# Adaptive gates folded into the weights, the residual added straight from the bank, a narrower last projection, and a new order of steps

### What is the reference?

```python
sh_msa, sc_msa, g_msa, sh_mlp, sc_mlp, g_mlp = jnp.split(jax.nn.silu(c) @ W_ada + b_ada, 6, axis=-1)
h = norm(x) * (1 + sc_msa) + sh_msa
q, k, v = split_heads(h @ W_qkv + b_qkv)              # layers 1 and 3 also normalise q and k by head
o = softmax(q @ k.T * HD ** -0.5) @ v
x = x + g_msa * (merge_heads(o) @ W_proj + b_proj)
h = norm(x) * (1 + sc_mlp) + sh_mlp
x = x + g_mlp * (gelu(h @ W_fc1 + b_fc1) @ W_fc2 + b_fc2)
# layer 2 in place of the last line:
x = x + g_mlp * sum(cw[:, e] * (gelu(h @ w1[e] + b1[e]) @ w2[e] + b2[e]) for e in range(4))
```

### Which lines change?

Both gates of a layer are multiplied into `W_proj` and `W_fc2` (with their bias rows) once, by three GpSimd instructions a layer, behind the layer's last `split_q`; those of the last layer follow behind those of layer 2. The first `proj` of a layer waits for all three. VectorE then adds the residual to the product straight from PSUM; the separate `add` step goes, and in layer 2 the residual enters with the first expert. In the last layer the three tiles without queries project to keys and values alone (288 columns for 432). `PARTS` and `HEAD_START` change, and with them the order on all engines.

```diff
@@ -140,22 +140,22 @@
     "out_copy": (("ACT", 0.53),), "turn_out": (("PE", 0.95), ("DVE", 0.5)),
     "turn_early": (("PE", 0.95), ("DVE", 0.25)), "turn_late": (("PE", 0.95), ("DVE", 1.2)),
     "share": (("DVE", 0.53), ("ACT", 0.11)), "scale_early": (("DVE", 0.3),),
-    "oT": (("PE", 0.45), ("ACT", 0.35)), "proj": (("PE", 0.56), ("DVE", 0.62)),
+    "oT": (("PE", 0.45), ("ACT", 0.35)), "proj": (("PE", 0.56), ("DVE", 0.22)),
     "logits": (("PE", 0.77), ("DVE", 0.28), ("ACT", 0.2)), "route": (("DVE", 1.83),),
     "fc1_last": (("PE", 0.38), ("ACT", 0.19)), "fc1_a": (("PE", 0.9),), "fc1_b": (("PE", 0.9), ("ACT", 0.51)),
-    "fc2_a": (("PE", 0.78),), "fc2": (("PE", 0.5), ("DVE", 0.26)), "add": (("DVE", 0.26),),
+    "fc2_a": (("PE", 0.78),), "fc2": (("PE", 0.5), ("DVE", 0.26)),
 }
 INPUTS_AT = {("qkv", 0, 0): 9.0, **{("var", 0, t, 0): 7.2 for t in range(NT)}}
 for l, at in enumerate((8.5, 15.0, 22.0, 95.0)):
     INPUTS_AT |= {("mods", l, 0): at, ("mods", l, 1): at + 2.0 * (l == 0)}
 
 HEAD_START = {
-    "gate": -4.8, "fc1_last": -8.7, "fc2": 2.4, "pv": -38.1, "oT": -15.6, "max_split": 0.5, "xT": -23.4,
-    "split_k": -21.7, "table": 12.8, "pv_one": -33.3, "head_var": -13.6, "max_rows": 30.2, "rows_q": 6.8,
-    "fc1_b": 32.8, "rows_k": -30.0, "turn_early": -25.4, "add": -6.0, "turn_max": -5.6, "exp": -5.7, "route":
-    -4.0, "scale_early": -5.2, "qkv_tail": 3.1, "turn_k": -30.7, "split_q": 24.1, "proj": -22.3, "share": 0.9,
-    "turn_late": 25.1, "pv_two": -23.8, "mods": -0.4, "out_copy": 0.2, "xn": 26.7, "head_rstd_q": 0.2, "qkv":
-    -4.7, "turn_out": 26.5, "turn_q": -44.0,
+    "gate": -4.8, "fc2": 15.5, "pv": -14.9, "max_split": 7.5, "xT": -6.3, "split_k": -21.0, "table": 16.6,
+    "pv_one": -4.8, "head_var": 3.5, "max_rows": 22.7, "rows_q": -0.5, "fc1_b": 27.5, "turn_early": -35.2,
+    "exp": 18.0, "route": -5.8, "qkv_tail": -5.0, "turn_k": -17.6, "split_q": 8.8, "proj": 2.7, "share": 110.0,
+    "turn_late": 1.0, "pv_two": 30.9, "mods": -0.5, "turn_out": 16.3, "turn_q": -11.6, "max_early": -0.3,
+    "fc1_a": 47.7, "var": 38.3, "max_late": -22.7, "heads_k": 33.5, "pv_three": -24.8, "max": 6.5,
+    "head_rstd_q": -14.6, "turn_max": -0.5, "qkv": -1.7, "xn": 17.2, "rows_k": 7.9, "oT": -3.9, "logits": 1.1,
 }
 HOPS = {
     "PE": {"ACT": 0.2, "DVE": 0.2, "SP": 0.2},
...
@@ -255,7 +255,7 @@
     def chain_post(l, t):
 
         put(("oT", l, t), last(turning(l, t, LATE)), following("proj", (("proj", l, t), "PE")))
-        w = put(("proj", l, t), last(("oT", l, t)), last(("mods", l, 0)), following("add", last(("add", l, t))))
+        w = put(("proj", l, t), last(("oT", l, t)), following("add", last(("fc2", l, t, experts(l) - 1))))
         w = norm(l, t, 1, w)
         also((("xT", l, t, 1), "PE"), following("read", (("fc1_b", l, t, experts(l) - 1), "PE")))
         if l == MOE:
...
@@ -269,7 +269,7 @@
             put(("fc2_a", *s), last(("fc1_b", *s)), last(("fc1_last", *s)), following("fc2_a", (("fc2", *s), "PE")),
                 last(("route", l, t)) if l == MOE else None)
             last_fc2 = put(("fc2", *s), (("fc2_a", *s), "PE"))
-        return put(("add", l, t), last_fc2, last(("mods", l, 1)))
+        return last_fc2
 
     for l in range(LAYERS):
         for i in range(2):
...
@@ -735,7 +734,7 @@
                         sp.wait_ge(key_psum, use(KEY_BANKS, "exp", l, t, g, EARLY - 1) + 1)
                     parts, rows = q_parts[:, heads], queries_with_max(l, t, heads)
                 sp.dma_start_transpose(rows, parts.rearrange("p h c -> p (h c)")).then_inc(rows_landed[n % LANDS], 16)
-            sp.wait_ge(x_stored, no("add", LAST, 0) + 1)
+            sp.wait_ge(dve_read, use(DVE_BANK, "fc2_a", LAST, 0, 0) + 1)
             sp.dma_start(out, X[:, 0]).then_inc(out_stored, 16)
             sp.wait_ge(out_stored, 16)
 
...
@@ -887,7 +886,7 @@
                               use(DVE_BANK, *turning(l, step[2], LATE)) + 1, step)
                 if kind == "proj":
                     if step[2] == 0:
-                        pe.wait_ge(w_in[l], 16 * {MOE: 2 * NT, LAST: 2}.get(l, 1))
+                        pe.wait_ge(gates_folded, l + 1)
                         pe.wait_ge(pool_presets, 1)
                     take(DVE_BANK, dve_read, *step)
                     warm(ps[:, DVEB], step)
...
@@ -939,9 +938,12 @@
                         pe.wait_ge(qkv_in[l], 48)
                         pe.wait_ge(qkv_scaled, l + 1)
                     pe.wait_ge(act_read, use(ACT_BANK, "xT", *step[1:], 0) + 1)
-                    pe.matmul(ps[:, WIDE, 0:3 * C], hT[:, 0], w["qkv"], start=True, stop=False)
+                    cols = slice(0 if with_queries(l, step[2]) else C, 3 * C)
+                    pe.matmul(ps[:, WIDE, cols], hT[:, 0], w["qkv"][:, cols], start=True, stop=False)
                 if kind == "qkv_tail":
-                    pe.matmul(ps[:, WIDE, 0:3 * C], hT_tail[:, 0], w["qkv_tail"], start=False, stop=True).then_inc(qkv_psum, 1)
+                    cols = slice(0 if with_queries(l, step[2]) else C, 3 * C)
+                    pe.matmul(ps[:, WIDE, cols], hT_tail[:, 0], w["qkv_tail"][:, cols], start=False,
+                              stop=True).then_inc(qkv_psum, 1)
 
         @block.scalar
         def _(act):
...
@@ -1190,9 +1192,7 @@
                 if kind == "proj":
                     t = step[2]
                     dve.wait_ge(proj_psum, no(*step) + 1)
-                    dve.wait_ge(act_read, use(ACT_BANK, "mods", l, 0) + 1)
-                    from_bank(dve.tensor_tensor(tmp[:], ps[:, DVEB, 0:C], gate[:, l, 0], ALU.mult), *step)
-                    link(dve.tensor_tensor(xa[:], X[:, t], tmp[:], ALU.add))
+                    from_bank(dve.tensor_tensor(xa[:], ps[:, DVEB, 0:C], X[:, t], ALU.add), *step)
                 if kind == "var":
                     t, after = step[2:]
                     x = xa[:] if after else X[:, t]
...
@@ -1248,20 +1248,15 @@
                     dve.wait_ge(mlp_psum, no(*step) + 1)
                     o = ps[:, DVEB, 0:C]
                     if l != MOE:
-                        dve.wait_ge(act_read, use(ACT_BANK, "mods", l, 1) + 1)
-                        from_bank(dve.tensor_tensor(tmp[:], o, gate[:, l, 1], ALU.mult), "fc2_a", *step[1:])
+                        dve.tensor_tensor(X[:, step[2]], o, xa[:], ALU.add).then_inc(dve_read, 1)
+                        dve.wait_ge(dve_read, use(DVE_BANK, "fc2_a", *step[1:]) + 1)
                     elif e == 0:
-                        from_bank(dve.tensor_scalar(acc[:], o, cw[:, 0:1], None, ALU.mult), "fc2_a", *step[1:])
+                        from_bank(dve.scalar_tensor_tensor(out=acc[:], in0=o, scalar=cw[:, 0:1], in1=xa[:],
+                                                           op0=ALU.mult, op1=ALU.add), "fc2_a", *step[1:])
                     else:
-                        from_bank(dve.scalar_tensor_tensor(out=acc[:], in0=o, scalar=cw[:, e:e + 1], in1=acc[:],
+                        from_bank(dve.scalar_tensor_tensor(out=acc[:] if e < NE - 1 else X[:, step[2]], in0=o,
+                                                           scalar=cw[:, e:e + 1], in1=acc[:],
                                                            op0=ALU.mult, op1=ALU.add), "fc2_a", *step[1:])
-                if kind == "add":
-                    t = step[2]
-                    if l == MOE:
-                        dve.wait_ge(act_read, use(ACT_BANK, "mods", l, 1) + 1)
-                        link(dve.tensor_tensor(tmp[:], acc[:], gate[:, l, 1], ALU.mult))
-                    dve.tensor_tensor(X[:, t], xa[:], tmp[:], ALU.add).then_inc(x_stored, 1)
-                    dve.wait_ge(x_stored, no(*step) + 1)
                 if kind == "head_var":
                     f = 0 if with_queries(l, step[2]) else H
                     dve.wait_ge(qk_squared, no(*step) + 1)
...
@@ -1330,6 +1325,18 @@
                     link(pool.memset(earlier[:, e, e:NE], 0.0))
                 signal(pool.memset(earlier[:, 0], 0.0), pool_presets, 1)
 
+            def fold_gates(l):
+
+                pool.wait_ge(w_in[l], 16 * {MOE: 2 * NT, LAST: 2}.get(l, 1))
+                pool.wait_ge(qkv_in[l], 48)
+                pool.wait_ge(act_read, max(use(ACT_BANK, "mods", l, i) for i in range(2)) + 1)
+                w, e = W[l], experts(l)
+                pool.tensor_tensor(w["proj"], w["proj"], gate[:, l, 0], ALU.mult)
+                pool.tensor_tensor(w["proj_tail"], w["proj_tail"], gate[:, l, 0], ALU.mult)
+                deep = w["w2"].rearrange("p e c n -> p (e c) n")
+                signal(pool.tensor_tensor(deep, deep, gate[:, l, 1].unsqueeze(1).broadcast_to([P, e * FC, C]), ALU.mult),
+                       gates_folded, l + 1)
+
             for step in order["POOL"]:
                 kind, l = step[0], step[1]
                 if kind == "var":
...
@@ -1361,6 +1368,11 @@
                     signal(pool.memset(W[MOE]["tail"][:], 0.0), tails_cleared, 3)
                     load_qkv(pool, MOE)
```

(8 more changed lines are left out.)

### What does the profiler show before the change?

One profiled execution on the slowest core, in us unless ns is written; L12 is line 12 of the kernel. 1 busy time (PEld: TensorE's weight loads), 2 busy tenths in 40 slices (PEclk: granted clock), 3 DMA queues, 4 the chain that ended last, 5 costly groups with the idle time before them and its releaser, 6 DMA issues.

```text
span 447.9 us, 11645 instructions; the slowest of 8 cores (444.3 to 447.9 us)
## 1 busy us (share of the span) xinstructions
PE 394.6 (88%) x4586; PEld 295.3 (66%) x4586; DVE 299.3 (67%) x904; ACT 275.3 (61%) x533; POOL 109.9 (25%) x127
## 2 busy tenths in 40 slices
PE   3697899999988888999998888899799998796985
PEld 3364665767766465676776665588568888694764
DVE  7379899798365789969743888963874444417741
ACT  1256577679754486686985387697673853624652
POOL 5155400116386480001240220000007020301100
PEclk9999699999999899999999999999999999999999
DMA  7500101325021021312110001210310000000000
GB/s 184 164 1 1 39 13 39 62 34 85 27 62 32 30 91 15 38 35 60 36 36 1 0 1 15 38 26 1 30 20 12 16 1 1 0 1 1 3 1 7
DMA packets 23071, 14.11 MB, mean 31 GB/s; under 512 B 20503, under 2 KB 21669, under 8 KB 23002
## 3 DMA queue, kind: packets, MB, share of 16 engines
q1 hardware_dynamic: 21770, 8.68, 10.3%
q0 software_dynamic: 1248, 4.69, 3.8%
HBM read 8.57 MB, written 0.07 MB: 19 GB/s over the span
## 4 chain that ended last, share of the span: by engine, by line
PE 58%; DVE 24%; ACT 8%; issue 4%; DMA 4%; POOL 2%; ACTq 0%; DVEq 0%; SPq 0%; POOLq 0%
DVE mx L1140 10%; PE ps L785 9%; PE ps L872 8%; PE ps L786 7%; PE ps L856 7%; PE ps L931 6%; PE ps L822 6%; PE ps L762 4%; DMA q_rows<-q_parts 4%; PE ps L944 3%; PE ps L942 3%; PE ps L838 2%; DVE q_parts L1154 2%; DVE mx L1136 2%; DVE q_parts L1155 1%
## 5 line engine op out<-in xcount | busy, mean ns | idle before, releaser
L964 ACT ACTIVATE probs<-ps 128x512 f32<-128x512 f32 x208 | 117.0, 593 | 45.2 <-PE ps L856 40.9
L1140 DVE TENSOR_REDUCE mx<-ps 128x1 f32<-128x512 f32 (+1 forms) x208 | 126.7, 643 | 19.7 <-PE ps L822 18.9
L822 PE MATMUL ps<-k_rows,q_rows 96*128 96x512 bf16 (+1 forms) x208 | 73.2, 376 | 8.8 <-DVE mx L1140 7.0
L1338 POOL TENSOR_TENSOR rstd<-var,half 128x1 f32<-128x1 f32 x29 | 16.1, 556 | 235.9 <-DVE var L1207 198.1
L872 PE MATMUL ps<-probs,v_unit 128*10 128x128 f32 x1664 | 58.9, 276 | 0.3 <-ACT probs L964 0.3
L856 PE MATMUL ps<-q_rows,k_rows 128*128 128x128 bf16 x576 | 50.9, 220 | 4.8 <-DMA q_rows<-q_parts 3.7
L785 PE MATMUL ps<-hT,main 128*128 128x128 f32 (+1 forms) x250 | 51.5, 288 | 2.5 <-ACT hT_tail L986 1.4
L856 PEld LDWEIGHTS ps<-q_rows,k_rows 128*128 128x128 bf16 x576 | 38.6, 98 | 20.6 <-ACT probs L964 6.8
L1343 POOL TENSOR_TENSOR hrstd<-hvar,half 128x16 f32<-128x16 f32 x13 | 38.2, 2936 | 48.9 <-DVE hvar L1272 32.6
L786 PE MATMUL ps<-hT_tail,tail 128*128 128x128 f32 (+1 forms) x250 | 48.2, 275 | 0.0
L872 PEld LDWEIGHTS ps<-probs,v_unit 128*10 128x10 f32 x1664 | 39.2, 92 | 10.7 <-issue 3.5
(11 more groups left out here) (181 smaller groups left out, 633.4 us busy)
## 6 DMA issues: line engine op xcount, KB each, us to landing
main<-in_main SPq DMA_DIRECT2D x2, 720.0 KB, 7.7
main<-in_main POOLq DMA_DIRECT2D x4, 333.5 KB, 3.3
main<-in_main POOLq DMA_DIRECT2D x4, 333.0 KB, 3.7
ada<-in_ada SPq DMA_DIRECT2D x6, 216.0 KB, 4.8
main<-in_main POOLq DMA_DIRECT2D x2, 360.0 KB, 3.8
q_rows<-q_parts SPq DMA_TRANSPOSE x36, 2.5
main<-in_main SPq DMA_DIRECT2D x2, 216.0 KB
main<-in_main POOLq DMA_DIRECT2D x2, 216.0 KB, 3.7
```

The source lines that it names most:

```text
L822: pe.matmul(bank[:, 0:width], q_rows[0:MROW, h, tile_cols(t)], keys[0:MROW, h, 0:width], start=True, stop=True).then_inc(max_psum, 1)
L964: act.activation(flat(probs[:, n % RING]), ps[:, KEYB + bank % 2], ACT.Exp).then_inc(key_read, 1)
L1140: dve.tensor_reduce(mx[:, t, part, step[3]:step[3] + 1], scores[:, 0:width], AX.X, ALU.max).then_inc(max_read, 1)
```

### How long did it take before?

| what | value |
|---|---|
| median of three timed runs | 452.73 us |
| profiled execution, its own time | 450.26 us |
| span of the slowest core in it | 447.9 us (cores 444.3 to 447.9) |
| TensorE matmuls busy | 394.6 us (88%) |
| VectorE busy | 299.3 us (67%) |
| ScalarE busy | 275.3 us (61%) |
| GpSimd busy | 109.9 us (25%) |
| chain that ended last, by engine | PE 58%, DVE 24%, ACT 8%, issue 4%, DMA 4%, POOL 2% |

### Did it help?

The edit cost 1.2% of the run time.

The change made the kernel slower: 457.05 us median (456.17 to 457.71, four runs) against 451.93 us for the kernel before timed beside it, ratio 1.0119 with a 95% interval of 1.0094 to 1.0143.

A forecast was written before the change was run, and what follows sets the result against it. TensorE was taken to carry 58% of the chain that ended last, VectorE 24%. Gains of 2.6 + 1.6 + 1.1 + 1 = 6.3 us gave 446.4 us, range 438.5 to 453.5 us.

The forecast's parts named there:

- I count nothing for it: GpSimd's added weight multiplications, estimated 2.2 us an ordinary layer and 6.8 us the expert layer, cost nothing while attention goes on.
- 2.6 + 1.6 + 1.1 = 5.3 us: VectorE work exposed at four layer ends 2.6 us, a quarter of its remaining 6.5 us 1.6, narrower last projection 1.1.
- 9.1 counted: VectorE time removed from proj, fc2 and expert-tile multiplications and adds: 3.9 + 2.7 + 2.5 us.
- The gain of 1 us for the new order: New order on all engines, made for shorter VectorE parts: the open term, given 1 us of gain.
- The way to the other side: 9 us of GpSimd work ahead of expert layer's first proj and second norm, plus order gaps: about 457 us.

### Why was the prediction wrong?

The forecast was 446.4 us with a gain of some 6 us; the kernel took 457.05 us.

**The main cause of the loss is that GpSimd's multiplications of the gates into the weights (the fold) shut VectorE out of SBUF at the head of the attention of layers 0, 1 and 2; the last layer's stand with layer 2's.** With those twelve instructions left out (the gates left out of the computation, all else as in the change) the kernel took 448.55 us, ratio 0.9904 (0.9875 to 0.9933) to the kernel before; with them 457.05 us, ratio 1.0119. They cost 8.5 us by the medians and 9.7 us by the ratios. In the order of the kernel before, the change took 458.58 us with the twelve instructions and 447.18 us without: 11.4 us.

The largest single loss is in layer 2, where a 2,880-column multiplication ran 6.25 us, a cast of four numbers on VectorE took 5.63 us for a usual 0.18, TensorE stood 4.91 us behind it, and its granted clock fell from 1.00 to 0.66 in the 4 us that followed. All eight cores had such a cast (5.18 to 5.63 us); with the multiplications left out the longest on any core took 0.28 us, and no core's clock fell there. Between the profiled executions with and without them, by the median of the cores, this place cost 6.6 us and the head of layer 1 2.5 us, where the cast took 1.49 us. Layer 0 gave 1.2 us, no more than two executions with the same work there differ by.

**"I count nothing for it": this step failed.** The prediction put the cost of the added GpSimd work at nothing; it was 8.5 us or more. GpSimd's work was sized about right, an estimated 2.2 and 6.8 us a fold for 2.7 (0.51 + 0.48 + 1.70) and 7.6 (0.51 + 0.85 + 6.25) measured. It was then dropped because GpSimd is busy only a quarter of the span. That asks whether GpSimd has time, and not what else stops while it works. The fold was put behind the last `split_q` of a layer, and that is where VectorE splits the last keys and makes the last row maxima, with TensorE waiting for both.

The trace of the kernel before had a small case of it. A cast of four numbers stood behind a GpSimd instruction that clears a tile, and ended with it, at 49.0 us; on every core one such cast took 1.03 to 1.20 us for a usual 0.18:

```profile
46.49 2.50 POOL L1361 MEMSET tail<- 128x2884 f32 x1
...
47.83 1.19 DVE L1154 CAST q_parts<-mx 128x4 bf16<-128x4 f32 x1
```

**The value of the saved work fits as a sum.** Saved VectorE and TensorE work was counted at 2.6 + 1.6 + 1.1 = 5.3 us. With the change in the old order and no fold, the kernel took 447.18 us beside 452.18 us for the kernel before: 5.0 us, and 3.1 to 6.3 us by the interval of the ratio. That run keeps the new waits, and its activations have other values, since the gates are missing. No run took the three terms apart, and two counts under them were off. VectorE lost 9.7 us of multiplications and adds by the rows, for 9.1 counted. The projection to queries, keys and values is four matmuls a tile where two were counted: 30.6 us busy before (64 matmuls), 29.1 after (52 of 432 columns and 12 of 288), so 1.5 us less for 1.1.

**The gain of 1 us for the new order is not there.** The new order with the old arithmetic took 457.21 us, 5.3 us more than the kernel before, so by itself it is worse, and it needs the shorter VectorE parts or the narrower projection. With both and without the fold the new and the old order took 448.55 and 447.18 us, ratios 0.9904 (0.9875 to 0.9933) and 0.9896 (0.9860 to 0.9932): no difference that can be measured. With the fold they took 457.05 and 458.58 us, ratios 1.0119 (1.0094 to 1.0143) and 1.0155 (1.0112 to 1.0198), which overlap as well. So the order did not bring the loss, though it loads ScalarE's tables 40 times for 30, at 1.28 us each. What costs 5.3 us when the new order meets the old arithmetic was not taken apart.

**The way to the other side had the time by luck, and not the mechanism.** It said that the fold would stand on GpSimd ahead of the expert layer's first projection and second norm, and that the new order would open gaps, for 457 us. But GpSimd was waiting when that norm came, by its own timeline in the kernel after:

```profile
302.54 0.55 POOL L1345 TENSOR_TENSOR rstd<-var,half 128x1 f32<-128x1 f32 x1 [18.86 <-DVE var L1207]
```

Its last multiplication had ended at 283.7 us and it had been idle for 18.86 us, so neither the projection nor the norm waited for it. Time went to VectorE being held, 21 to 27 us earlier.

**A second theory fell as well.** After the result the new order seemed to be most of the loss, since the profiled cores of the two kernels were 7.3 us apart before the long instruction. That compared two orders step by step, while the two orders do not reach the same step at the same point of their work: without the fold the new order was 5.7 us behind the kernel before at that step, by the median of the cores, and still faster at the end. The change in the old order, 458.58 us, refuted the theory.

**What stays open.** Cutting the 2,880 columns into 20 instructions brought 2.6 us in the new order (454.47 us); in the old one (457.79 us for 458.58) the difference is inside the intervals. How much of the cost is the held VectorE and how much TensorE's lower clock behind it was not taken apart. Where the fold could stand without holding VectorE at a bad moment was not tried.

### What carries over to other kernels?

Before work is moved to an idle GpSimd, look at what VectorE does in that stretch: a cast or a two-input operation within SBUF can wait for the whole GpSimd instruction, however small it is, so the price is the length of the GpSimd instruction on VectorE's path and not GpSimd's own load. Long GpSimd operations would belong where VectorE reads PSUM or has slack, which no run here tried; cutting them shortens the longest wait but leaves many short ones. When a change has a new order in it, run old and new order with and without the new work: here the order and the work each looked guilty alone, and only these runs together showed that the work was.

### What did the runs show of the hardware?

- Which VectorE instructions are held. With the 2,880 columns cut into 20 pieces of some 0.45 us, the cast within SBUF took 0.27 to 0.41 us and the subtraction with two inputs in SBUF mostly 0.41 us, for a usual 0.18 each, but the row-maximum reductions from PSUM took 0.68 to 0.69 us as without the fold, and two copies of keys from PSUM 1.27 us for 1.28.
- It goes both ways. GpSimd's 144-column multiplication took 0.85 us at 273.92 us, beside a VectorE subtraction of 0.76 us within SBUF, and 0.48 us where VectorE reduced from PSUM.
- A held VectorE instruction counts as busy. VectorE's busy time was 299.1 to 300.7 us on the eight cores of the kernel after, and 291.3 to 291.7 us in the same order with GpSimd's multiplications left out: these 7.5 us and more are waits that no list of waits shows under VectorE.
- A GpSimd instruction that only writes holds a cast too: the 2.50 us clearing of a tile held one for 1.19 us in the kernel before.
- The Trainium skill, page "SBUF — State Buffer", section "Who interferes with whom", says that whichever of the two starts first holds the shared pair and the other blocks fully, and that on this chip VectorE's reductions never contend. Both agree with the rows: the cast of 5.63 us ended with the GpSimd instruction that had started 0.65 us before it, and the reductions kept their 0.68 us.
